# Selective-scan, attention and feed-forward block on eight cores: silu of z in the front, reordered gate rounds, feed-forward in overlapped pairs

## The edit

- z is computed in the front: 16 products (12 units) from the normalized, transposed image, their silus on ScalarE, with the results stored to DRAM. The gate rounds load them (the 64 high channels twice, to both halves of the partitions) in place of transposing x, normalizing it and projecting it.
- The gate rounds have a new order on each engine: `unrotate` and `collect` are split in parts, the product with silu(z) goes to a buffer of its own, the doubling of y has its first half ahead of the barrier, and the banks of PSUM are dealt anew. `keep_busy` adds 16 small products around the barrier.
- The gram products of a round are made three rounds later in the gate stage, and five of the eight transposes of tokens too; the barrier between gate and attention is gone.
- Attention and feed-forward: the steps are by 512 tokens, the transposes and `up` of the next pair stand before `down` of this one, `up` goes through four banks, and the last two attention products stand behind the first pair's `up`.

The diff, cut to its core:

```diff
 (constants)
+Z_UNITS = [(kind, 2 * m + e) for m in range(NCH // 2) for kind, e in (("lo", 0), ("lo", 1), ("hi", 0))]
+Z_BANKS = (0, 1, 3, 4, 5)
+Z_SLOTS = 7
+Z_BEFORE = {4: 5, 7: 4}
 (SyncE, front)
+            for i, (kind, r) in enumerate(Z_UNITS):
+                slot = i % Z_SLOTS
+                sp.wait_ge(z_silu, i + 1)
+                if kind == "lo":
+                    sp.dma_start(z_dram[0:DLO, r * T:(r + 1) * T], z_st[slot]).then_inc(z_stored[slot], 16)
+                else:
+                    for e in range(2):
+                        sp.dma_start(z_dram[DLO:DI, (r + e) * T:(r + e + 1) * T], z_st[slot][e * DHI:(e + 1) * DHI, :]).then_inc(z_stored[slot], 16)
             rendezvous(sp, 0)
 (ScalarE, front)
-            for (kind, c), products in zip(PLACED, PRODUCTS_BEFORE):
+            for i, ((kind, c), products) in enumerate(zip(PLACED, PRODUCTS_BEFORE)):
...
+                for _ in range(Z_BEFORE.get(i, 0)):
+                    silu_z(unit)
+                    unit += 1
                 silu_lo(c) if kind == "lo" else silu_hi(c)
+            for i in range(unit, len(Z_UNITS)):
+                silu_z(i)
 (TensorE, front)
             for c in PE_CHUNKS:
                 convolve(c)
+            for i in range(len(Z_UNITS)):
+                gate_rows(i)
 (GpSimd, gate rounds)
                 gate(0)
+                gate(1)
                 for r in range(NCH):
                     inverse_deviation(r)
-                    if r + 1 < NCH:
-                        gate(r + 1)
-                    if r >= 2:
-                        scale(r - 2)
-                scale(NCH - 2)
+                    if r:
+                        scale(r - 1)
+                    if r + 2 < NCH:
+                        gate(r + 2)
                 scale(NCH - 1)
-                rendezvous(pool, 2)
 (ScalarE, gate rounds)
-                rendezvous(act, 1)
                 double(0, 0)
+                double(1, 0)
+                rendezvous(act, 1)
                 double(0, 1)
                 shift(0)
-                gates(0)
-                double(1, 0)
-                squares(0)
+                double(1, 1)
                 save_bypass(0)
-                double(1, 1)
-                shift(1)
-                gates(1)
                 for r in range(NCH):
-                    save_out(r)
+                    squares(r)
+                    if r + 1 < NCH:
+                        shift(r + 1)
                     if r + 2 < NCH:
                         double(r + 2, 0)
-                        normal(r + 2)
-                    if r + 1 < NCH:
-                        squares(r + 1)
+                    save_out(r)
+                    if r:
+                        square_centered(r - 1)
                     if r + 2 < NCH:
                         double(r + 2, 1)
                     if r + 1 < NCH:
                         save_bypass(r + 1)
-                    if r + 2 < NCH:
-                        shift(r + 2)
-                        gates(r + 2)
-                    if r:
-                        square_centered(r - 1)
+                    if r >= NCH - 2:
+                        save_turned(r - NCH + 2)
 (TensorE, gate rounds)
+                def keep_busy(to, rounds):
+                    for _ in range(rounds):
+                        for j in range(NJ):
+                            pe.matmul(bank(to)[j * CW:(j + 1) * CW, :], ident[:, j * CW:(j + 1) * CW], xw_lo[:, 0:2, :].rearrange("p k d -> p (k d)"), start=True, stop=True)
+                def gram(r):
+                    pe.wait_ge(ln_scaled, r + 1)
+                    for t in range(r * QT, (r + 1) * QT):
+                        mm = pe.matmul(small(D + 1, G_AT, D + 1), xa[:, t, :], xa[:, t, :], start=(t == 0), stop=(t == TT - 1))
...
-                turn_x(0)
-                turn_x(1)
-                project_z(0)
-                project_z(1)
-                mean(0)
-                project_bypass(0)
-                project_out(0)
+                bypass_lo(0)
+                bypass_lo(1)
+                keep_busy(4, 2)
+                rendezvous(pe, 1)
+                keep_busy(4, 2)
+                mean_bypass(0)
+                turn_bypass(0)
                 for r in range(NCH):
+                    project_out(r)
                     if r + 1 < NCH:
-                        mean(r + 1)
+                        mean_bypass(r + 1)
                     if r + 2 < NCH:
-                        turn_x(r + 2)
+                        bypass_lo(r + 2)
                     turn_out(r)
                     if r + 1 < NCH:
-                        project_bypass(r + 1)
-                    if r + 2 < NCH:
-                        project_z(r + 2)
-                    if r + 1 < NCH:
-                        project_out(r + 1)
-                rendezvous(pe, 2)
+                        turn_bypass(r + 1)
+                    if r >= 3:
+                        gram(r - 3)
+                    if r >= NCH - 2:
+                        turn_tokens(r - NCH + 2)
+                gram(NCH - 3)
+                turn_tokens(2)
+                gram(NCH - 2)
+                turn_tokens(3)
+                turn_tokens(4)
+                gram(NCH - 1)
 (TensorE, attention and feed-forward)
-                gram()
-                turn_tokens(0)
                 keyed()
+                turn_tokens(5)
                 key_value()
                 folded()
+                turn_tokens(6)
                 mixed()
-                for m in range(NCH // 2):
-                    attend(m)
-                    if m + 1 < NCH // 2:
-                        turn_tokens(m + 1)
-                for c2 in range(NCH // 2):
-                    turn_normed(c2)
-                    up(c2, 0)
-                    up(c2, 1)
-                    down(c2, 0)
-                    down(c2, 1)
+                turn_tokens(7)
+                for n in range(4):
+                    attend(n)
+                attend(4)
+                attend(5)
+                turn_normed(0)
+                turn_normed(1)
+                up(0)
+                up(1)
+                attend(6)
+                attend(7)
+                for c in range(0, NCH, 2):
+                    if c + 2 < NCH:
+                        turn_normed(c + 2)
+                        turn_normed(c + 3)
+                        up(c + 2)
+                        up(c + 3)
+                    down(c)
+                    down(c + 1)
```

More of the change, by code:

```diff
@@ L170, in build, with z_dmas, z_done @@
         product = cvw(NSLOT * T).rearrange("p (i t) -> p i t", t=T)
+        z_st = [arena[:, NG * T + i * T:NG * T + (i + 1) * T] for i in range(4)] + [cvw(T) for _ in range(Z_SLOTS - 4)]
         assert cvw.at <= XT_AT, cvw.at
+        z_dram = nc.dram_tensor("z_rows", (DI, L), F32, kind="Internal").ap()
+        def z_dmas(i):
+            return 1 if Z_UNITS[i][0] == "lo" else 2
+        def z_done(i):
+            return 16 * sum(z_dmas(m) for m in range(i % Z_SLOTS, i + 1, Z_SLOTS))
         class Within(Carve):
@@ L215, in build @@
         shared = cv.at
-        dup_d, dup_a, dup_h = ([cv(DUPW) for _ in range(2)] for _ in range(3))
+        dup_a = [cv(DUPW)]
+        cv.at = AFTER_DRIVES
+        dup_d = [cv(DUPW) for _ in range(2)]
+        dup_a.append(cv(DUPW))
+        dup_h = [cv(DUPW) for _ in range(2)]
         y_sh = [cv(T, DHI) for _ in range(2)]
[L218 to L221, removed]
+        yv, sqv, gv = ([[cv(T), cv(T, DHI)] for _ in range(2)] for _ in range(3))
         o_w = [cv(T, D + 1) for _ in range(2)]
@@ L224, in build @@
         var_t, rs_t = cv(TT), cv(TT)
+        x_turned = [cv(T, D + 1) for _ in range(EARLY_TURNS)]
+        assert cv.at <= ARENA - 4 * T
+        cv.at = ARENA - 4 * T
+        zv = [[cv(T), cv(T)] for _ in range(2)]
         cv = Carve()
@@ L231, in build @@
         m_sb = cv(D, D + 1)
-        xaT = [cv(T, D + 1) for _ in range(2)]
+        xaT = [x_turned[n] if n < EARLY_TURNS else cv(T, D + 1) for n in range(NCH)]
         qx = [cv(T // 4, D).bitcast(F8) for _ in range(2)]
@@ L448, in pre @@
                     store_c(ch)
+                    for i in range(len(Z_UNITS) - Z_SLOTS, len(Z_UNITS)):
+                        wait_apart(sp, z_stored[i % Z_SLOTS], z_done(i))
                     store_delta(ch)
@@ L463, in image, with load_z @@
                 load(late_loads, late_loaded)
+                def load_z(r):
+                    p, rows = r % 2, z_dram[DLO:DI, r * T:(r + 1) * T]
+                    sp.dma_start(zv[p][0], z_dram[0:DLO, r * T:(r + 1) * T]).then_inc(z_loaded[p], 16)
+                    for h in range(2):
+                        sp.dma_start(zv[p][1][h * DHI:(h + 1) * DHI, :], rows).then_inc(z_loaded[p], 16)
+                load_z(0)
+                load_z(1)
                 load_x(x_again)
@@ L467, in image @@
                 rendezvous(sp, 1)
-                rendezvous(sp, 2)
+                for r in range(2, NCH):
```

(167 more changed lines are left out.)

279 lines of the change are left out of this document (139 added, 140 removed).

## What the kernel has to compute

```
xz = gn(x) @ in_proj_w.T;  xh, z = split(xz)            # 64x64 image, 96 -> 2 x 192 channels
xc = silu(depthwise_conv3x3(xh) + conv_b)
# four selective scans over the diagonal orders of the image (16 states, 4096 steps)
h = h * exp(delta * A) + (delta * u) * B;  y = C . h + D * u
y = y01[inv_d] + y01[inv_a]                             # back to image order
yn = (y - mean(y)) * rsqrt(var(y) + 1e-5) * ln_w + ln_b # over 192 channels
x = x + (yn * silu(z)) @ out_proj_w.T
t = tokens(x)                                           # 4096 x 96
n = ln(t); q, k, v = split(n @ Wqkv + bqkv)             # 6 heads, no softmax
t = t + ((q k^T) v * 16**-0.5) @ Wff + bff              # = n_aug @ M, M from the gram n_aug^T n_aug
t = t + ffn(ln(t))                                      # 96 -> 384 -> 96, rounded to fp8 (e5m2) and fp16
```

## Baseline

| | us |
|---|---|
| median of 3 runs | 1289.63 (1279.69 to 1312.68) |
| the profiled execution, its own time | 1292.68 |
| span of its slowest core | 1290.8 |
| spans of all cores | 1278.8 to 1290.8 |
| mean granted clock of TensorE, by core | 0.933 to 0.942 |

### Profiler output for the unedited kernel

The page is one execution under the profiler, slowest core; times in us unless marked ns, Lnnn a source line. Parts: engine busy times, 40 slices in busy tenths (PEclk is TensorE's granted clock), DMA queues, the critical chain, the costliest instruction groups (busy, mean ns, idle before and its releaser), DMA issues.

```text
span 1290.8 us, 62625 instructions; the slowest of 8 cores (1278.8 to 1290.8 us)
## 1 busy us (share of the span) xinstructions
PE 1112.0 (86%) x27532; PEld 593.4 (46%) x27532; DVE 1082.7 (84%) x1123; ACT 852.5 (66%) x1325; POOL 992.0 (77%) x580
## 2 busy tenths in 40 slices
PE   6925988988989999989898989999999876899676
PEld 3413545544545455555544545545555443222463
DVE  4782889999989999999999989999999898366366
ACT  3464667777777767766767767776777652577134
POOL 3722889989999999999988889889999987035321
PEclk8967899999999999999999999999999998699855
DMA  5004655555555555555555555655555553000001
GB/s 153 1 0 115 156 133 134 133 132 140 142 144 148 146 142 145 144 136 144 149 132 132 132 140 146 151 154 141 136 139 147 132 132 89 0 1 1 1 1 50
DMA packets 146442, 145.00 MB, mean 112 GB/s; under 512 B 72207, under 2 KB 106640, under 8 KB 146172
## 3 DMA queue, kind: packets, MB, share of 16 engines
q1 hardware_dynamic: 146172, 141.00, 42.3%
HBM read 122.57 MB, written 18.35 MB: 109 GB/s over the span
## 4 chain that ended last, share of the span: by engine, by line
PE 49%; issue 17%; DVE 12%; POOL 12%; ACT 6%; SPq 2%; DMA 0%; POOLq 0%; DVEq 0%; ACTq 0%
PE ps L957 23%; PE ps L967 12%; DVE arena L1255 8%; POOL arena L283 7%; PE ps L924 4%; PE ps L925 3%; ACT arena L695 2%; POOL arena L537 2%; PE ps L939 1%; PE ps L1129 1%; DVE arena L269 1%; POOL arena L571 1%; DVE u_hi L1239 1%; POOL arena L503 1%; PE ps L883 1%
## 5 line engine op out<-in xcount | busy, mean ns | idle before, releaser
L1255 DVE TENSOR_TENSOR_SCAN arena<-arena,ps 128x512 f32<-128x512 f32 x768 | 908.6, 1252 | 88.6 <-PE ps L957 85.4
L283 POOL TENSOR_TENSOR arena<-arena 128x1024 f32<-128x1024 f32 x384 | 758.4, 1993 | 84.1 <-DVE arena L1255 81.0
L957 PE MATMUL ps<-arena 64*32 64x128 f32 x24576 | 489.1, 281 | 95.7 <-issue 62.5
L695 ACT ACTIVATE arena<-arena,expA 128x512 f32<-128x512 f32 x768 | 485.0, 713 | 112.3 <-PE ps L967 103.8
L957 PEld LDWEIGHTS ps<-arena 64*32 64x32 f32 x24576 | 368.7, 106 | 350.9 <-issue 347.9
L967 PE MATMUL ps<-arena,gather 128*32 128x512 f32 x1536 | 265.2, 606 | 7.0 <-POOL arena L283 5.4
L924 PE MATMUL ps<-u_lo,xw_lo 128*128 128x512 f32 x128 | 74.4, 663 | 26.5 <-DVEq L150 25.4
L967 PEld LDWEIGHTS ps<-arena,gather 128*32 128x32 f32 x1536 | 45.3, 108 | 88.0 <-issue 75.2
L659 ACT ACTIVATE arena<-ps 128x256 f32<-128x256 f32 x64 | 31.1, 488 | 77.6 <-PE ps L939 77.6
L503 POOL TENSOR_TENSOR arena<-arena,u_hi 128x512 f32<-128x512 f32 x32 | 41.1, 1285 | 36.6 <-ACT arena L635 36.6
L925 PE MATMUL ps<-u_hi,xw_hi 128*128 128x512 f32 x128 | 66.3, 599 | 0.0
(11 more groups left out here) (157 smaller groups left out, 900.7 us busy)
## 6 DMA issues: line engine op xcount, KB each, us to landing
arena<-delta_rows SPq DMA_DIRECT2D x384, 128.0 KB, 3.2
arena<-b_runs SPq DMA_DIRECT2D x256, 128.0 KB
arena<-c_rows SPq DMA_DIRECT2D x256, 128.0 KB, 3.0
delta_rows<-arena SPq DMA_DIRECT2D x32, 256.0 KB, 2.7
delta_rows<-arena SPq DMA_DIRECT2D x32, 128.0 KB, 3.8
b_runs<-arena SPq DMA_DIRECT2D x256, 4.0 KB, 1.9
b_runs<-arena SPq DMA_DIRECT2D x4, 512.0 KB, 5.9
arena<-in_x SPq DMA_DIRECT2D x4, 384.0 KB, 6.9
```

The source lines that it names most:

```text
L283: return eng.tensor_tensor(ch.weighed(s)[:, :, flip], ch.span(s)[:, :, flip], c_row[:, :, flip], ALU.mult)
L695: act.activation(ch.span(s, a), delta_rep[:, g, :], ACT.Exp, scale=expA[:, ch.k, i:i + 1]).then_inc(decay_ready, 1)
L957: mm = pe.matmul(to, du_t[ch.par][rows, k, g * CW:(g + 1) * CW], spots[rows, j, :, :], start=True, stop=True)
L1255: dve.tensor_tensor_scan(ch.span(s, a)[:, flip], ch.span(s, a)[:, flip], driven[:, :, a][:, flip], before, ALU.mult, ALU.add).then_inc(sca ...
```

## On the chip

The kernel now needs 3.5% less time.

The median went from 1290.01 to 1242.01 us; the ratio is 0.965 (95% interval 0.961 to 0.9691). The ratio and its interval leave out the runs in which the cores of one die ran at a lower granted clock, as in one run of the kernel after (1288.04 us), which the medians hold. The forecast was 1254 us, with a range of 1238 to 1270 and 0.74 for faster by over 2%.

A forecast was written before the change was run, and what follows sets the result against it. The prediction took TensorE to bound the gate rounds and the engine chain the feed-forward; savings of 12 + 7 + 8 + 4 + 6, less 2 lost in the front, made 35 us, so 1254 us, range 1238 to 1270.

The forecast's parts named there:

- TensorE is the limit: 42.6 busy in 45.0 at full clock: Gate rounds of the kernel before: TensorE's work bounds them, at 11.2 us a round, with VectorE and ScalarE near 30.
- 12 in all: Gate rounds: fewer projections and transposes, less the added gram products, save 1.5 us a round with bubbles, 12 us in all.
- The strongest way to the other side: Rounds stay at 11 us through VectorE and GpSimd, feed-forward gains nothing, silus stall the front 15 us: 1290 us; no separate chance.
- The start of the rounds, 7 us: Ahead of the first gate round: without cold projections of z and with half the doubling before the barrier, 7 us go.
- Gram products and barrier, 8 us: Behind the gate rounds: 7 of the 8.46 us of gram products leave the chain, and the barrier 1.
- Transposes of tokens, 4 us: Between gram and feed-forward: token transposes, 1.71 us a pair, move ahead and save 4 us.
- Feed-forward, 6 us: Feed-forward pairs: bound by the chain through the engines, overlap takes a pair from 8.5 to near 6.8 us, 6 over four.
- Front, 2 us lost: Front before the scans: 12 added silus and 16 products delay VectorE, and last stores precede the barrier, losing 2 us.
- The scans stay as they are: Scans, from 110 to 1130 us: unchanged, so the change wins only in the last 190 us and loses in the first 110.

## Afterwards

### Why the prediction had the time about right, and its main reason wrong

**The cause of the gain.** The kernel gained 45 us (ratio 0.965), which is what the stretches behind the scans give. The largest part is in the gate rounds: from the first channel mean to the last output projection 93.4 us before (99.0 when the same kernel was profiled again), 72.3 after. There it is the new order together with the lighter TensorE. The new order with as much work on TensorE as before gave about half of it, z moved alone gave nothing:

| gate rounds, us | old order | new order |
|---|---|---|
| z projected by TensorE | 93.4 | 83.2 (equal work of other data, in six of eight rounds) |
| z from the front | 105.8 | 72.3 |

("Old order, z from the front" is the kernel before with z alone moved; "new order, z projected" is the kernel after with as many transposes and products put back, results unused.) The old round of 11.2 us had two limits at once. One was TensorE's work. The other was a loop: output projection, mean, centring, then GpSimd's gate, then the next projection. The gate waited for the squares of both halves of the channels and stood in GpSimd's program behind the deviation, which itself waited for transposes and variance; the projection waited for both halves of the gate. The change cut the loop to 8.4 us and TensorE's work to 8.5 us a round (34.02 in four). TensorE's share comes of two things: z gone, 2.4 us (busy 8.84 us in a round without it, 11.20 with it), and 1.0 us from the high halves of mean and bypass, which the new order puts side by side on the two halves of the partitions, where they run at the same time (1.06 us for both, 2.08 one after the other); 0.7 of gram came in.

**"TensorE is the limit: 42.6 busy in 45.0 at full clock".** This is the step that failed. With z moved to the front and nothing else, 2.8 us of TensorE's records a round were gone and at full clock the round stayed at 11.2 us, with 2.37 us of idle time that ended with GpSimd's gate; in other rounds the clock fell and they took 12.8 us and more. The kernel became 1.2% slower (1.0088 to 1.0159). The profile of the kernel before showed it already. The 42.6 of 45.0 us are three rounds in which TensorE never idles and the last one, which has no z left to project and is as long (stretches of 11.2 us: TensorE busy 11.20, then 8.84; the idle time ends with GpSimd's gate, L537):

```profile
1178.00:1189.20 11.20, 11.20 (x37) 3.24 (x36) 7.66 (x18) 8.98 (x14) 5.67 (x6) 1.00 0.01 1
1189.20:1200.40 11.20, 8.84 (x30) 2.41 (x29) 7.09 (x18) 4.72 (x9) 5.73 (x6) 1.00 0.00 0
1200.40 1.59 PE L1052 MATMUL ps<-arena,u_lo 128*64 128x512 f32 x3 [2.37 <-POOL arena L537]
```

A round that loses 2.4 us of TensorE's work and keeps its length is held by something else as well. The Trainium skill, in "Perfetto Trace Analysis", section "Identifying the Most-Contended Engine", says that matmul busy time "is not a good measure of how close you are to roofline". The trace agrees that it says little here: with z moved and filler work of no use in the gap, TensorE was busy 44.80 of 44.80 us, and the kernel took as long as before (ratio 0.996, 0.9916 to 1.0004).

**"12 in all" for the rounds.** This term was worked out from TensorE's work alone, and by that alone nothing would have come; that the rounds shortened at all is luck as far as this reason goes, as the same change cut the loop. They gave 18: 21.1 us for the stretch, less the 3.3 that its first round was longer than the others. A round lost z (2.8 us of records, 2.4 of TensorE's time) and the 1.0 us of the paired halves, for which the prediction had no term, and 0.7 of gram came in (2.6 us for 24 records in four rounds). The period fell by 2.4, from 11.24 to 8.85; the prediction had taken 1.1 us for the gram, from a stretch whose granted clock was 0.66, and a further discount for bubbles.

**The strongest way to the other side** was that the rounds stay at 11 us, bound by the loop through VectorE and GpSimd. That loop was real and did hold the round at 11.2 us; what kept it from deciding the time was the order of GpSimd's program, waits by halves of the channels and a buffer of its own for the gate. With these three edits alone on top of the moved z, the stretch went from 105.8 to 81.4 us and the kernel to a ratio of 0.9874. The change had all three (the lines of the diff above show the order alone); the prediction gave them no term. How much each is worth was not tried apart.

**The start of the rounds, 7 us.** Measured 5.6: 2.3 between the last scan and the first mean, and 3.3 by which the first round was longer than the others before and is not after. With z alone moved the first part fell as well (15.6 to 12.5 us), but the first round stayed at 14.7 to 16.2 us.

**Gram products and barrier, 8 us.** Measured 8.4.

**Transposes of tokens, 4 us.** Measured 8.6 from the last gram product to the first `up`. Three things lie in it that the term left out. The clock: attention ran at a granted clock of 0.50 before, where 48 attention records took 11.0 us; after, the first 48 took 6.1 at 0.90. Two of the eight attention steps moved behind the first `up`, 3.4 us that now count in the next stretch. Against that, TensorE now waits 6.7 us ahead of the feed-forward part, for a normalization that ends on GpSimd. No run took these apart; with the feed-forward part the two stretches gave 14.1 us, against 10 forecast.

**Feed-forward, 6 us.** Measured 5.5. The period fell further than forecast (5.7 us, not 6.8; now VectorE is busy 11.3 of 11.4). The stretch now holds two attention steps (3.4 us) and the filling of the overlapped pairs as well; how the difference splits is not shown. With the pairs put in turn again this part took 7.2 us longer, at 8.7 us a pair whether the granted clock was 0.50 or 0.70.

**Front, 2 us lost.** Measured 1.6 to the first scan, in one profile of each kernel; the kernel before, profiled again, took 1.3 us longer there than the first time, so this term can't be told from the spread.

**"The scans stay as they are".** In the two profiles they were 12.8 us shorter after. The code is the same; the unchanged kernel profiled once more had 960.2 us in place of 969.9. Five profiles of kernels with the old tail had 960 to 973, three with the new one 955 to 957. So a difference of this size can come by itself. But all five with the old tail lie above all three with the new one (the nearest, 960.2 and 957.1), so whether a part belongs to the program stays open.

### What to carry to other kernels

A busy TensorE does not prove that its work is the limit: follow one period of the loop across the engines before its work is priced, and look for an engine that does this round's late step ahead of the next round's early one. Look for a round that already lacks the work to be removed: if it is as long as the others, something else holds them too (here 11.2 us with z and without). Removing work from an engine that a loop of equal length holds gave nothing here until the loop was cut, and cost through the clock; cut both in one change. When a round is split over engines, the order on the engine in the middle, waits by halves and an output buffer of its own can be worth more than the removal of whole products: here they took 24 us off the gate rounds together, where the products alone took off none.

### What the runs showed of the hardware

- Less work made TensorE slower. With z alone moved, so with gaps of 2.4 us in rounds of 11.2, the granted clock fell to 1.2 GHz (its level 0.50) for 24 to 76 us of the gate stretch, depending on the core, and the stretch took 98.1 to 115.1 us; with filler work in the gaps it was 92.9 to 98.2, the clock low for 13 to 24 us, in the first two rounds alone. The Trainium skill's "TensorE: Matmul & The Clock Gate", section "HAM oscillation — how this bites in real kernels", tells of a loop that idles each turn and so runs cold each turn. The trace agrees in kind: in this kernel the fall came in some rounds and not in others, and eight cores with the same program differed by 17 us.
- Two products with operands of 64 rows, one on partitions 0 to 63 and the other on 64 to 127, ran at the same time when they stood side by side in TensorE's program: with work put back into the new order, the second started 0.01 us after the first (1102.50 and 1102.51), and both were through in 1.06 us; in the kernel before, each took that time for itself (1.06 and 1.02 us), other products between them.
- The cold spell after a stall can last into the second round or end with the first: 99 or 93 us for the same rounds of the unchanged kernel on different cores.
- ScalarE, VectorE and GpSimd wait in program order, which the Trainium skill states in "PSUM — Partial Sum Buffer", section "Engine vs sequencer instructions" ("queues are strict FIFO"). The trace agrees: with z alone moved, the last of a gate's inputs, the squares on ScalarE, ended at 1146.29 us, and the gate began at 1146.75, when GpSimd's deviation of the round before, 1.0 us long and ahead of it in the program, was done.
